# A one-core language-model tower: zero rows in sixteen transfers, smaller fill sources, softmax maxima by block transpose and two transfers, and two front steps on VectorE

## The chip, the cores and the metric

The kernel runs on one core of a Trainium2 chip. The metric is the device time of one execution in microseconds (us). Engines go by short names: PE is TensorE (PEld its weight loads), DVE is VectorE, ACT is ScalarE, POOL is GpSimd and SP is SyncE, which here only issues transfers. A line number such as L970 is a line of the kernel before.

## The reference

Tokens (2048, width 128) pass two layers. The part that matters here is the front of the first layer and its attention:

```python
emb = jnp.take(W.T, x, axis=0) + b + pe                    # token table, positions
h = layer_norm(x); k, v, r = (time_shift(h, tm) @ W + b)   # time mixing
rec = recurrence(decay, first, k, v)                       # a scan over the tokens
x = x + 0.5 * (jnp.tanh(r) * rec @ Wo + bo)
x = x + 0.5 * (jnp.tanh(cr) * (gelu(ck) @ Wcv + bcv))      # channel mixing
scores = jnp.einsum('bqhd,bkhd->bhqk', q, k) / jnp.sqrt(HD) # 8 heads of 16, 2048 keys
attn = jax.nn.softmax(scores, axis=-1)
o = jnp.einsum('bhqk,bkhd->bqhd', attn, v) @ Wo + bo
# then 8 experts, one chosen for each token (argmax), and a second layer
```

The choice of an expert for each token is carried out with a table of 2944 slots of 512 bytes in device memory: rows of tokens are scattered into it, and slots without a token must hold zeros.

## The kernel before

**The front** works on four chunks of 512 tokens. For each chunk POOL gathers token rows (`gather`), DVE adds the positions and takes the statistics (`embedded`), POOL forms the reciprocal deviations (`rstd`), ACT normalizes (`normed0`), PE transposes (`channels1`), DVE mixes neighbours (`mixed`), PE multiplies (`keys1`, `values1`, `receptance`), DVE scans (`recurrent`), POOL multiplies the scan's result by the gate (`gated_rec`), and PE forms the output (`mixed_out`). Channel mixing (`mixed2`, `hidden1`, `values2`) and the projections to queries, keys and values follow. Each engine has its program written out by hand, a list of such steps with a chunk number, and it goes through the list strictly in order; steps meet in semaphores only.

**The attention** has 16 units (`UNITS`): four query chunks of 512 by four pairs of heads. A unit needs the exact maximum of each query's scores first, since the maximum is subtracted inside the score matmul: the stacked operands `QE` (queries) and `KST` (keys) have 16 more rows for each head, which are ones in `KST`; in `QE` two of them hold the negated maximum as a high and a low part, and the others are zero. So for each unit 32 matmuls (L1473, `max_scores`) write a bank each of scores, and 32 DVE reductions (L970, `maxes`) take their maxima. Then 16 steps k follow, with two score matmuls (L1562, `scores`), two exponentials on ACT (L724) and eight small matmuls with the values (L1575, `weigh`). The max matmuls of the next unit are interleaved one for one with the score matmuls of this one, `LEAD` = 2 * `AHEAD` + 1 = 11 of them ahead. When a unit's 32 maxima are complete, DVE negates and splits them (`negated`, L1028 to L1033) into `AM`; PE spreads them over the queries with four matmuls (`with_max`, L1608) into a bank of the ring of three score banks, and ACT copies two groups of 16 rows from it into `QE` (`max_rows`, L692 and L693).

**SP's queue** carries, in order: the inputs and front weights; the fills of the stacks (`stack_set`), which copy ones from the first 16 partitions of `V` (four transfers of 256 KB) and zeros from `AM`; the later weights; the stacks of queries and keys; then for each unit u, once its first score matmul can go, five small transfers for the next unit's `QE` and five for the second next unit's `QM`. In unit 0 they are followed by 4 MB of expert weights (L342, L343), and in unit 3 by one transfer that writes all 2944 slots from one row of zeros (L348). POOL waits for it (L469) before it scatters, after the attention.

## Time and profile before

| | us |
|---|---|
| median of 3 runs | 966.74 |
| lowest, highest | 966.16, 971.09 |
| the profiled execution: its own time | 968.36 |
| the profiled execution: span of its trace | 966.5 |

All readings below come from the one profiled execution. Times are from the start of its span; what lies around the span is 1.86 us. "idle before" names what an engine waited for ahead of a group, and the chain of waits follows the last instruction back to what released each step.

### The profile page before, as it was taken

What the parts mean: (1) busy time and instruction counts of PE and PEld (TensorE: products, weight loads), DVE (VectorE), ACT (ScalarE), POOL (GpSimd) and SP (SyncE); (2) the same over time, 40 slices, a digit from 0 to 9 for tenths busy, and PEclk for the clock granted to TensorE, in tenths of its full rate; (3) what the DMA queues carried; (4) which work ended last, traced back from release to release, by engine and by line L of the source; (5) the groups of instructions that cost most, each with busy time, mean ns of one, the idle gap of its engine ahead of it and who ended that gap; (6) DMA issues with size and microseconds to landing.
All of it is one profiled execution on the core that took longest, in us unless ns stands there. A gap on an engine that the chain in (4) does not pass through costs nothing.

```text
span 966.5 us, 15593 instructions
## 1 busy us (share of the span) xinstructions
PE 741.8 (77%) x5603; PEld 395.9 (41%) x5603; DVE 689.1 (71%) x2196; ACT 478.9 (50%) x937; POOL 173.3 (18%) x176
## 2 busy tenths in 40 slices
PE   0467989999269999999999645943907569788997
PEld 0233444333124334333433435941605545554553
DVE  4696578999349999999992272427499999541566
ACT  1484513888348898888888403731303124333000
POOL 6844120000001000000000041036103314313000
PEclk9799965999779999999999856975756567757999
DMA  8300217302530000001020002110000000100000
GB/s 154 100 1 1 52 33 180 110 17 32 33 32 18 18 18 17 23 21 26 17 76 23 1 30 82 34 47 22 2 0 2 2 1 3 41 4 1 11 12 22
DMA packets 23949, 31.84 MB, mean 33 GB/s; under 512 B 5744, under 2 KB 17280, under 8 KB 22848
## 3 DMA queue, kind: packets, MB, share of 16 engines
q1 hardware_dynamic: 22336, 27.70, 12.9%
q0 software_dynamic: 1536, 3.15, 1.4%
q8 instruction: 44, 0.72, 0.3%
q14 instruction: 33, 0.27, 0.1%
HBM read 16.60 MB, written 5.11 MB: 22 GB/s over the span
## 4 chain that ended last, share of the span: by engine, by line
PE 56%; DVE 25%; issue 7%; POOL 6%; ACT 4%; DMA 2%; ACTq 0%; DVEq 0%; POOLq 0%
PE banks L1575 13%; PE banks L1562 11%; PE banks L1900 6%; PE banks L1473 5%; DVE s_mq L970 5%; DVE s_normed L1269 3%; DVE s_normed L1275 3%; PE banks L1712 2%; PE banks L1721 2%; PE banks L1363 2%; DVE s_w_rwkv L1278 2%; DVE s_w_rwkv L1264 2%; DVE s_w_rwkv L1272 2%; POOL s_vals L477 2%; POOL slots_in L472 2%
## 5 line engine op out<-in xcount | busy, mean ns | idle before, releaser
L970 DVE TENSOR_REDUCE s_mq<-banks 128x1 f32<-128x512 f32 x512 | 316.4, 682 | 46.1 <-PE banks L1473 44.3
L1473 PE MATMUL banks<-s_kstack,s_qmax 64*128 64x512 f32 x512 | 203.9, 481 | 30.4 <-issue 26.6
L724 ACT ACTIVATE s_probs<-banks 128x512 f32<-128x512 f32 x344 | 185.8, 597 | 60.2 <-PE banks L1562 47.7
L1562 PE MATMUL banks<-s_qexp,s_kstack 64*128 64x512 f32 x512 | 191.6, 457 | 0.5
L1562 PEld LDWEIGHTS banks<-s_qexp,s_kstack 64*128 64x128 f32 x512 | 78.5, 187 | 107.7 <-ACT s_probs L724 62.1
L1575 PE MATMUL banks<-s_probs,s_vals 128*32 128x256 f32 x1376 | 110.7, 394 | 1.6 <-ACT s_scratch L699 0.3
L1473 PEld LDWEIGHTS banks<-s_kstack,s_qmax 64*128 64x128 f32 x512 | 83.6, 194 | 50.1 <-issue 29.5
L724 ACT ACTIVATE s_scratch<-banks 128x512 f32<-128x512 f32 x168 | 90.8, 597 | 15.5 <-PE banks L1562 9.7
L1363 PE MATMUL banks<-s_ident,s_scratch 128*128 128x128 f32 x160 | 34.3, 375 | 82.8 <-POOL s_scratch L505 33.7
L1363 PEld LDWEIGHTS banks<-s_ident,s_scratch 128*128 128x128 f32 x160 | 25.5, 191 | 93.9 <-POOL s_scratch L505 34.5
L465 POOL TENSOR_TENSOR s_scratch<-s_scratch,s_normed 128x512 f32<-128x512 f32 x3 | 3.8, 1281 | 304.2 <-ACT s_scratch L714 304.2
L1900 PE MATMUL banks<-s_vals,s_scratch 128*128 128x512 f32 x128 | 57.5, 608 | 0.0
L1575 PE MATMUL banks<-s_scratch,s_vals 128*32 128x256 f32 x672 | 54.6, 397 | 0.5
L1575 PEld LDWEIGHTS banks<-s_probs,s_vals 128*32 128x32 f32 x1376 | 27.6, 108 | 56.3 <-ACT s_probs L724 30.2
L1900 PEld LDWEIGHTS banks<-s_vals,s_scratch 128*128 128x128 f32 x128 | 24.6, 195 | 30.2 <-issue 29.8
L1363 PE MATMUL banks<-s_ident,s_normed 128*128 128x128 f32 x48 | 10.4, 365 | 34.4 <-DVE s_normed L880 32.0
L811 ACT ACTIVATE s_probs<-banks 128x512 f32<-128x512 f32 x16 | 9.5, 598 | 48.3 <-PE banks L1363 48.3
L498 POOL TENSOR_TENSOR s_scratch<-s_scratch,s_probs 128x512 f32<-128x512 f32 x16 | 22.0, 1373 | 41.1 <-ACT s_probs L803 41.1
L1346 DVE TENSOR_SCALAR s_scratch<-banks,s_cw 128x128 f32<-128x128 f32 x32 | 9.8, 346 | 25.9 <-PE banks L1900 25.9
L505 POOL TENSOR_TENSOR s_scratch<-s_scratch 128x2048 f32<-128x2048 f32 x3 | 13.5, 4513 | 74.2 <-DVE s_scratch L1283 74.2
L477 POOL DMA_INDIRECT s_vals<-slots_out,s_slot x16 | 15.5, 972 | 59.5 <-DMA slots_out<-s_scratch 55.2
L1349 DVE SCALAR_TENSOR_TENSOR s_scratch<-banks,s_cw,s_scratch 128x128 f32<-128x128 f32 x96 | 26.1, 342 | 0.0
(281 smaller groups left out, 1238.1 us busy)
## 6 DMA issues: line engine op xcount, KB each, us to landing
s_scratch<-in_moe_w SPq DMA_DIRECT2D x2, 2048.0 KB, 11.3
slots_in<-in_zrow SPq DMA_DIRECT2D x1, 1472.0 KB, 46.4
slots_out<-s_scratch SPq DMA_DIRECT2D x11, 128.0 KB, 1.8
s_scratch<-in_pe SPq DMA_DIRECT2D x1, 1024.0 KB, 4.8
s_kstack<-s_vals SPq DMA_DIRECT2D x4, 256.0 KB, 10.0
s_qmax<-s_qhi SPq DMA_DIRECT2D x16, 64.0 KB, 1.9
s_qmax<-s_qlo SPq DMA_DIRECT2D x32, 32.0 KB, 2.0
s_qmax<-s_qhi SPq DMA_DIRECT2D x32, 32.0 KB, 2.0
```

Source lines behind the costliest of these rows:

```text
L477: pool.indirect_dma_start(V[:, t * D:(t + 1) * D], None, ys, bass.IndirectOffsetOnAxis(ap=slot[:, t:t + 1], axis=0)).then_inc(emb_in[c], 16)
L498: pool.tensor_tensor(sl, sl, PB[:, k * CT:(k + 1) * CT], ALU.mult).then_inc(s["hsw_ready"], 1)
L724: act.activation(prob(m)[:, h, :], ring(score_slot(u, k, h)), ACT.Exp, scale=HD ** -0.5).then_inc(s["ring_out"], 1)
L970: dve.tensor_reduce(mq[:, 2 * t + h, kq:kq + 1], mbank(m), AX.X, ALU.max).then_inc(s["mxr_done"], 1)
L1269: did(dve.match_replace(W[:, r, :], t8[:, 0, r, :], ns[:, r, :], NEG))
L1275: did(dve.match_replace(W[:, r, :], t8[:, 1, r, :], W[:, r, :], NEG))
L1349: ins = dve.scalar_tensor_tensor(dst, src, cw[:, g, e:e + 1], dst, ALU.mult, ALU.add)
L1363: ins = pe.transpose(dst[:, t * P:(t + 1) * P], src(t), ID[:, :])
L1473: pe.matmul(mbank(m), QM[u % 2][head_rows(h), t * P:(t + 1) * P], KST[head_rows(h), u % PAIRS, kq * CT:(kq + 1) * CT], start=True, stop=Tr ...
L1562: pe.matmul(ring(r), KST[head_rows(h), u % PAIRS, k * P:(k + 1) * P], QE[u % 2][head_rows(h), :], start=True, stop=True, tile_position=(64 ...
L1575: ins = pe.matmul(B[6][g:g + 32, 0:CT // 2].rearrange("p (a n) -> p a n", n=P), valh(k, 2 * j + h), tiles, start=k == 0, stop=k == TILES - ...
L1900: ins = pe.matmul(B[b0 + half], S[c][:, (2 + k) * CT + t * P:(2 + k) * CT + (t + 1) * P], wex[:, k, half * CT:(half + 1) * CT], start=k == ...
```

## The change

- The zero rows of the slot table go out in 16 transfers of 184 rows, one behind the other transfers of each attention unit, instead of one transfer in unit 3.
- The fills of the stacks come from a new 128 x 2 x 128 tile `FILL` (ones and zeros, the source repeated by a step of zero), and are issued behind the later weights. `V` gets ones in its second half only.
- The maxima: `negated` splits into a 128 x 32 `AM`, and one DVE block transpose (32 x 32 blocks) writes `AMT`. SP copies `AMT` to device memory, waits, and copies two rows for each head into `QE`, with two transfers. `with_max` on PE, the two copies on ACT and their slot in the ring of score banks are gone. `QE`'s other rows are filled with zeros once.
- `AHEAD` is 8 (LEAD 17), and `negated` comes ahead of `normalize` and the norm of the last chunk in each unit.
- `normed0` moves from ACT to DVE and `gated_rec` from POOL to DVE, and the hand-written orders of PE, ACT, DVE and POOL in the front, and of the first unit's maxima, are changed around them.

The diff, cut to its core (some indentation is cut too; the other lines of the hand-written orders are of the same kind):

```diff
-AHEAD = 5
+AHEAD = 8
...
-IDR = sb("identr", [P, P], f32r)
-AM = sb("amax", [P, TPC, P], f32r)
+AM = sb("amax", [P, 2, 2, 2, TPC], f32r)
+AMT = sb("amaxT", [P, 2, 32], f32r)
...
-    return 2 * TILES + (u >= 1) + late + (u + 1 < UNITS)
+    return 2 * TILES + (u >= 1) + late
-    return 1 + sum(unit_slots(v) for v in range(u))
+    return sum(unit_slots(v) for v in range(u))
...
-    extra = (u >= 1 and k > 3) + (late and k > 10) + (late and k > 12) + (u + 1 < UNITS and k > 13)
+    extra = (u >= 1 and k > 3) + (late and k > 10) + (late and k > 12)
...
     sp.dma_start(ID[:, :], A["ident"]).then_inc(s["w_misc"], 16)
     sp.dma_start(bckc[:, :], A["bckc"]).then_inc(s["w_misc"], 16)
     sp.dma_start(wr, A["w_rwkv"]).then_inc(s["w_rwkv"], 16)
-    sp.wait_ge(s["ones_ready"], 1)
-    for g in range(2):
-        r = slice(64 * g + 32, 64 * g + 48)
-        for i in range(2):
-            sp.dma_start(KST[r, 2 * i:2 * i + 2, :].bitcast(f32),
-                         V[0:16, :].rearrange("p (j t) -> p j t", j=2)).then_inc(s["stack_set"], 16)
-            sp.dma_start(QM[i][r, :].bitcast(f32),
-                         AM[0:16, :, :].rearrange("p t n -> p (t n)").bitcast(f32)).then_inc(s["stack_set"], 16)
     sp.wait_ge(emb_in[CHUNKS - 1], 16 * TPC)
     sp.dma_start(wck, A["w_ck"]).then_inc(s["w_ck"], 16)
...
+    sp.wait_ge(s["ones_ready"], 1)
+    ones = FILL[0:16, 0, :].unsqueeze(1).to_broadcast([16, PAIRS * TILES, P])
+    zeros = FILL[0:16, 1, :].unsqueeze(1).to_broadcast([16, 2 * TPC, P])
+    for g in range(2):
+        r = slice(64 * g + 32, 64 * g + 48)
+        sp.dma_start(KST[r, :, :].bitcast(f32).rearrange("p j (k n) -> p (j k) n", n=P), ones).then_inc(s["stack_set"], 16)
+        sp.dma_start(QMS[r, :, :].bitcast(f32).rearrange("p i (k n) -> p (i k) n", n=P), zeros).then_inc(s["stack_set"], 16)
+        sp.dma_start(QES[r, :, :].bitcast(f32).rearrange("p i (k n) -> p (i k) n", n=P), zeros).then_inc(s["stack_set"], 16)
...
+    def max_rows(u):
+        sp.wait_ge(s["nm_ready"], u + 1)
+        sp.wait_ge(s["stack_set"], 96)
+        rows = ys[(u % 2) * 32:(u % 2) * 32 + 32, :].rearrange("r (x b) -> (r x) b", b=32)
+        sp.dma_start(rows, AMT[:, u % 2, :].bitcast(f32)).then_inc(s["mx_out"], 16)
+        sp.wait_ge(s["mx_out"], 16 * (u + 1))
+        for h in range(2):
+            sp.dma_start(QE[u % 2][64 * h + 32:64 * h + 34, :].bitcast(f32).rearrange("l (t i b) -> l t i b", i=4, b=32),
+                         rows.rearrange("(i z h l t) b -> z h l t i b", i=4, h=2, l=2, t=TPC)[0, h]).then_inc(qe_in[u % 2], 16)
...
+    max_rows(0)
             query_stack(u + 2, QM[u % 2], qm_in[u % 2])
+        if u + 1 < UNITS:
+            max_rows(u + 1)
-        if u == 3:
-            sp.dma_start(xs, A["zrow"].to_broadcast([XS, D])).then_inc(s["xs_zero"], 16)
+        sp.dma_start(xs[u * XS // UNITS:(u + 1) * XS // UNITS, :],
+                     A["zrow"].to_broadcast([XS // UNITS, D])).then_inc(s["xs_zero"], 16)
...
-        pool.wait_ge(s["rec_ready"], c + 1)
-        pool.wait_ge(s["tr_ready"], c + 1)
-        pool.tensor_tensor(S[0][:, ch(c)], S[3][:, ch(c)], S[4][:, ch(c)], ALU.mult).then_inc(s["z_ready"], 1)
-    pool.wait_ge(s["w_pe"], 32)
-    step(pool.tensor_scalar(rowv("bo"), rowv("bo"), 0.5, None, ALU.mult))
+    pool.wait_ge(s["w_pe"], 32)
+    step(pool.tensor_scalar(rowv("bo"), rowv("bo"), 0.5, None, ALU.mult))
+    halved_bias(0)
-    gated_rec(0)
-    halved_bias(0)
+    halved_bias(1)
-    gated_rec(1)
-    halved_bias(1)
+    halved_bias(2)
-    gated_rec(2)
-    gated_rec(3)
-    halved_bias(2)
+    residual1(2)
-    residual1(2)
+    residual1(3)
-    residual1(3)
...
-    pool.wait_ge(s["xs_zero"], 16)
+    pool.wait_ge(s["xs_zero"], 16 * UNITS)
...
-    def normed0(c):
-        act.wait_ge(s["ln_rstd"], c + 1)
-        normed(c, tokv(0), H, 1, RB, s["xh_ready"])
...
-        if c == 0:
-            act.wait_ge(s["stack_set"], 128)
...
-    normed0(0)
     channels1_out(0)
-    once_normed(0)
     gate_out(0)
     value_out(0)
-    normed0(1)
+    once_normed(0)
+    receptance_out(0)
     channels1_out(1)
-    receptance_out(0)
     once_normed(1)
-    normed0(2)
+    channels1_out(2)
     gate_out(1)
-    channels1_out(2)
     value_out(1)
...
-    def max_rows(u):
-        act.wait_ge(s["qe_done"], u + 1)
-        act.activation(QE[u % 2][32:48, :], ring(qexp_slot(u))[32:48, :], ACT.Copy)
-        act.activation(QE[u % 2][96:112, :], ring(qexp_slot(u))[96:112, :], ACT.Copy).then_inc(s["ring_out"], 1)
...
-    max_rows(0)
...
-            if k == 13 and u + 1 < UNITS:
-                max_rows(u + 1)
...
-    step(dve.memset(AM[:, :, :].bitcast(f32), 0.0))
-    dve.memset(V[:, :], 1.0).then_inc(s["ones_ready"], 1)
+    step(dve.memset(AM[:, :, :, :, :].bitcast(f32), 0.0))
+    step(dve.memset(FILL[:, 1, :], 0.0))
+    dve.memset(FILL[:, 0, :], 1.0).then_inc(s["ones_ready"], 1)
+    step(dve.memset(V[:, T:2 * T], 1.0))
+    step(dve.memset(h2T[:, 0:1], 0.0))
...
+    def normed0(c):
+        dve.wait_ge(s["ln_rstd"], c + 1)
+        normed(0, c, tokv(0), H, RB, s["xh_ready"])
...
-        dve.tensor_tensor(v, v, S[6][:, ch(c)], ALU.add).then_inc(s["rec_ready"], 1)
+        did(dve.tensor_tensor(v, v, S[6][:, ch(c)], ALU.add))
+    def gated_rec(c):
+        dve.wait_ge(s["tr_ready"], c + 1)
+        settle()
+        dve.tensor_tensor(S[0][:, ch(c)], S[3][:, ch(c)], S[4][:, ch(c)], ALU.mult).then_inc(s["z_ready"], 1)
...
+            dve.wait_ge(s["mix2_ready"], CHUNKS)
...
     step(dve.memset(S[6][:, 0:1], 0.0))
+    normed0(0)
     embedded(1)
     mixed(0)
+    normed0(1)
     embedded(2)
     recurrent(0)
+    gated_rec(0)
+    embedded(3)
     mixed(1)
-    embedded(3)
+    normed0(2)
     mixed_in(0)
+    normed0(3)
     mixed(2)
     recurrent(1)
+    gated_rec(1)
     mixed(3)
-    dve.wait_ge(s["stack_set"], 128)
-    step(dve.memset(h2T[:, 0:1], 0.0))
     mixed2(0)
     mixed_in(1)
     recurrent(2)
+    gated_rec(2)
     recurrent(3)
+    gated_rec(3)
+    mixed_in(2)
     mixed2(1)
-    mixed_in(2)
+    mixed_in(3)
     gated2(0)
-    mixed_in(3)
     residual1(0)
     gated2(1)
     mixed2(2)
+    residual1(1)
     query_low(0)
...
-    maxes(0, 0, TPC)
     query_low(2)
     key_low(2)
     values(2)
+    maxes(0, 0, 2 * TPC)
     query_low(3)
-    maxes(0, TPC, 2 * TPC)
     key_low(3)
+    maxes(0, 2 * TPC, 3 * TPC)
     values(3)
-    maxes(0, 2 * TPC, 4 * TPC)
+    maxes(0, 3 * TPC, 4 * TPC)
...
         step(dve.tensor_reduce(nm[:, :], mq[:, :, :], AX.X, ALU.max, negate=True))
-        if u >= 1:
-            dve.wait_ge(s["qe_done"], u)
-        nmv = nm[:, :].rearrange("p (t h) -> p t h", h=2)
-        step(dve.tensor_copy(AM[:, :, 32::64], nmv))
-        dve.tensor_tensor(AM[:, :, 33::64], nmv, AM[:, :, 32::64].bitcast(f32), ALU.subtract).then_inc(s["nm_ready"], 1)
+        if u >= 2:
+            dve.wait_ge(s["mx_out"], 16 * (u - 1))
+        nmv = nm[:, :].rearrange("p (t h) -> p h t", h=2)
+        hi, lo = AM[:, 0, :, 0, :], AM[:, 0, :, 1, :]
+        step(dve.tensor_copy(hi, nmv))
+        step(dve.tensor_tensor(lo, nmv, hi.bitcast(f32), ALU.subtract))
+        dve.transpose(AMT[:, u % 2, :].bitcast(f32), AM[:, :, :, :, :].rearrange("p z h l t -> p (z h l t)").bitcast(f32)).then_inc(s["nm_ready"], 1)
...
         if more:
-            maxes(u + 1, AHEAD, AHEAD + 3)
-        if more:
-            maxes(u + 1, AHEAD + 3, AHEAD + 8)
+            maxes(u + 1, AHEAD, 16)
+            negated(u + 1)
         if u >= 1:
             normalize(u - 1)
         if u >= PAIRS and u % PAIRS == 1:
             stats3(u // PAIRS - 1)
         if u >= PAIRS and u % PAIRS == 2:
             normed3(u // PAIRS - 1)
-        if more:
-            maxes(u + 1, AHEAD + 8, 16)
-            negated(u + 1)
         if u + 2 < UNITS:
             maxes(u + 2, 0, AHEAD)
...
     values1(0)
+    channels1(1)
     receptance(0)
-    channels1(1)
     mixed_out(0)
     keys1(1)
     channels1(2)
     values1(1)
+    channels1(3)
     receptance(1)
-    channels1(3)
     keys1(2)
     values1(2)
     receptance(2)
     channels2(0)
+    keys1(3)
     mixed_out(1)
...
     queries(2)
+    keys(2)
+    values(2)
     pe.wait_ge(s["h2T_ready"], CHUNKS)
     pe.wait_ge(s["h1_ready"], CHUNKS)
     pe.wait_ge(s["tr_ready"], CHUNKS)
-    pe.wait_ge(s["stack_set"], 128)
+    pe.wait_ge(s["stack_set"], 96)
     pe.wait_ge(qm_in[0], 80)
     first_maxes(0)
-    keys(2)
-    values(2)
     channels4(3)
+    first_maxes(1)
     queries(3)
     keys(3)
-    first_maxes(1)
+    first_maxes(2)
     values(3)
-    first_maxes(2)
     first_maxes(3)
-    pe.wait_ge(s["identr_ready"], 1)
...
-    def with_max(u):
-        pe.wait_ge(s["nm_ready"], u + 1)
-        bank = ring(qexp_slot(u))
-        ring_free(qexp_slot(u))
-        for t in range(TPC):
-            ins = pe.matmul(bank[:, t * P:(t + 1) * P], AM[:, t, :], IDR[:, :], start=True, stop=True)
-        ins.then_inc(s["qe_done"], 1)
-    with_max(0)
-    pe.wait_ge(s["ring_out"], qexp_slot(0) + 1)
-    pe.wait_ge(qe_in[0], 80)
+    pe.wait_ge(qe_in[0], 112)
...
-            if k == 13 and u + 1 < UNITS:
-                with_max(u + 1)
-            pe.wait_ge(s["ring_out"], qexp_slot(u + 1) + 1)
-            pe.wait_ge(qe_in[(u + 1) % 2], 80 * ((u + 1) // 2 + 1))
+            pe.wait_ge(qe_in[(u + 1) % 2], 112 * ((u + 1) // 2 + 1))
```

## Rows read from the trace of the kernel before

**Rows 1.** The page's slices: DMA share in 40 equal slices, tenths.
```profile
DMA  8300217302530000001020002110000000100000
```
**Rows 2.** Three stretches: busy of PE, PEld, DVE, ACT, POOL, clock, DMA share, GB/s.
```profile
10.00:15.00 5.00, 0.00 (x0) 0.00 (x0) 2.12 (x5) 0.00 (x0) 3.48 (x4) 1.00 1.06 113
60.00:80.00 20.00, 15.89 (x40) 6.93 (x40) 19.19 (x31) 9.98 (x17) 11.71 (x9) 0.91 0.00 0
100.00:120.00 20.00, 19.30 (x70) 9.80 (x68) 9.69 (x23) 10.81 (x20) 3.59 (x7) 1.00 0.23 52
```
**Rows 3.** Timeline of the front on DVE: start, us, line, operation, idle before.
```profile
24.56 0.69 DVE L894 TENSOR_TENSOR s_resid<-s_resid,s_scratch 128x512 f32<-128x512 f32 x1 [7.62 <-DMA s_resid<-in_emb,s_idx]
...
132.86 0.75 DVE L948 SCALAR_TENSOR_TENSOR s_qlo<-banks,s_vec,s_qhi 128x512 fp32r<-128x512 f32 x1 [3.64 <-ACT s_qhi L626]
```
**Rows 4.** Timeline of the front on PE.
```profile
42.70 2.07 PE L1396 MATMUL banks<-s_w_rwkv,s_scratch 128*128 128x128 f32 x8 [5.90 <-POOL s_scratch L421]
```
**Rows 5.** DMA issues by line: count, KB each, us from issue to landing.
```profile
s_scratch<-in_moe_w SPq DMA_DIRECT2D x2, 2048.0 KB, 11.3
slots_in<-in_zrow SPq DMA_DIRECT2D x1, 1472.0 KB, 46.4
slots_out<-s_scratch SPq DMA_DIRECT2D x11, 128.0 KB, 1.8
```
**Rows 6.** DMA issues of 16 to 40 us alone.
```profile
s_resid<-in_emb,s_idx POOLq DMA_INDIRECT x8, 2.7
```
**Rows 7.** Timeline of SP's queue around unit 3.
```profile
230.03 0.59 SPq L348 DMA_DIRECT2D slots_in<-in_zrow  x1
245.11 5.87 SPq L297 DMA_DIRECT2D s_qexp<-s_qhi  x1
```
**Rows 8.** The chain of waits in order of time, attention: start, us, what.
```profile
249.32 26.04 issue
...
359.35 0.59 PE banks L1608 x4
...
360.51 0.43 PE banks L1562
360.94 0.23 PE banks L1473 x2
...
361.17 0.57 PE banks L1575 x8
```
**Rows 9.** Timeline of DVE in the attention.
```profile
238.76 0.18 DVE L1028 TENSOR_REDUCE s_nm<-s_mq 128x8 f32<-128x32 f32 x1
...
288.67 0.18 DVE L1028 TENSOR_REDUCE s_nm<-s_mq 128x8 f32<-128x32 f32 x1
...
330.29 1.11 DVE L880 TENSOR_SCALAR s_normed<-s_scratch,s_mv,s_ra 128x128 f32<-128x128 f32 x4
...
335.54 6.66 DVE L970 TENSOR_REDUCE s_mq<-banks 128x1 f32<-128x512 f32 x11
...
356.36 0.19 DVE L1028 TENSOR_REDUCE s_nm<-s_mq 128x8 f32<-128x32 f32 x1
...
356.88 0.69 DVE L970 TENSOR_REDUCE s_mq<-banks 128x1 f32<-128x512 f32 x1
...
373.55 0.19 DVE L1039 RECIPROCAL s_oden<-s_scratch 128x8 f32<-128x8 f32 x1
373.78 0.29 DVE L1041 TENSOR_TENSOR s_scratch<-s_scratch,s_oden 128x128 f32<-128x128 f32 x1
377.69 0.18 DVE L1028 TENSOR_REDUCE s_nm<-s_mq 128x8 f32<-128x32 f32 x1
...
401.69 0.19 DVE L1028 TENSOR_REDUCE s_nm<-s_mq 128x8 f32<-128x32 f32 x1
```
**Rows 10.** Timeline of ACT, last unit.
```profile
516.27 0.59 ACT L692 ACTIVATE s_qexp<-banks 16x512 fp32r<-16x512 f32 x1
...
519.72 2.08 ACT L724 ACTIVATE s_probs<-banks 128x512 f32<-128x512 f32 x4 [0.17 <-PE banks L1562]
```

37 lines of the change are left out of this document (15 added, 22 removed).

## The prediction

> **What bounds the kernel now.** I read the slices first. The DMA share is near full in the first slice, and it is up again in slices 10 and 11, in the middle of the attention, where nothing heavy should move [rows 1]. The chain of waits says what happened there: from 249.32 it holds 26.04 us in which the engine waited for nothing that the profile shows [rows 8]. SP's queue gives the cause. The zero rows are issued at 230.03, and the next transfers, the stack of unit 4's queries, take 5.87 us to issue from 245.11 on instead of the usual 0.59 [rows 7]; the zero rows need 46.4 us to land [rows 5]. The price shows in DVE's timeline: from one L1028 to the next an undisturbed unit takes 377.69 - 356.36 = 21.33 us, this one 288.67 - 238.76 = 49.91, which is 28.6 us more [rows 9].
>
> Then the undisturbed unit. PE's chain has steps of 0.43 + 0.23 + 0.57 = 1.23 us, and 0.59 us for the four matmuls that spread the maxima [rows 8]. DVE needs 6.66 / 11 = 0.605 us for a maximum, so 19.4 us for 32, then 356.88 - 356.36 = 0.52 for `negated` and 0.48 for `normalize`: 20.4 of 21.33 [rows 9]. PE and DVE are nearly equal, with PE slightly ahead as the bound.
>
> Last the front. The DMA engines are full (share 1.06) between 10 and 15 us at only 113 GB/s [rows 2], and DVE waits 7.62 us for the second chunk's token rows [rows 3]. PE stands 5.90 us ahead of `mixed_out(0)` because POOL's product comes behind a gather [rows 4]. Between 60 and 80 DVE is busy 19.19 of 20 us; between 100 and 120 PE is, 19.30 of 20 [rows 2].
>
> **The change part by part.**
>
> *Zero rows.* One piece is a sixteenth: 46.4 / 16 = 2.9 us [rows 5]. It is issued behind the handover of the maxima, some 5 us before the next unit's first score, and the `QM` stack behind it is needed only 7 steps (some 9 us) into that unit. Three times as long it would still be covered; without cover it costs its own length. The stall goes: -28.6 us. I know nothing that keeps part of it, except the rival on the handover below.
>
> *Maxima.* PE loses 0.59 us a unit, ACT two copies of 0.59 [rows 8, 10]. DVE gains one block transpose of 128x32, which no row shows: at least nothing, at most the 0.69 us of an elementwise 128x512 operation [rows 3]; I take 0.2, as the operations on 128x8 beside it (0.18 to 0.19) [rows 9]. A unit then needs 20.6 us on DVE and 21.33 - 0.59 = 20.74 on PE, so 20.8 instead of 21.33. Of the 14 unit intervals after the first, three hold a chunk's projection and statistics and take 401.69 - 377.69 = 24.00 [rows 9]; with `negated` early they may lose 1 us each. 14 x 0.5 + 1 = -8 us; the ends are 0 (the ring or ACT keeps the pitch) and -12.
>
> *Handover.* SP now blocks on `nm_ready` and on its own first transfer. Queued behind it are the zero rows and the next unit's stacks, which wait for that unit anyway. The path: transfer out 1.8 us (as `slots_out` [rows 5]), second load issued 0.6 us after the first [rows 7], in 2.7 us (as the gathers in a quiet stretch [rows 6]), with DVE's transpose and waits some 6 us. The maxima of the next unit are complete after step 8 of 16, so 7.3 steps of 1.3 us, 9.5 us, are there. Hidden, with 3.5 us to spare.
>
> *AHEAD 8.* Six more max matmuls run before the first score matmul, at DVE's 0.61 us [rows 9], and DVE's total is the same. But after DVE's last maximum, 3 more steps remain. Without max matmuls a step takes (2.08 + 0.17) / 2 = 1.12 us [rows 10]: +3.4; ACT's two copies in that stretch go: -1.2. Together +2.2 us (0 to +4).
>
> *First unit.* `keys` and `values` of chunk 2 come ahead of the first maxima, which fills DVE's idle 3.64 us [rows 3] partly: -2. PE spreads nothing and ACT copies nothing before the first score, but SP hands over only behind the last key stacks: another -2. Ends 0 and -6 for both. The 4 MB of expert weights now go behind the second handover, some 10 us later, need 11.3 us [rows 5], and with the small transfers behind them reach the point where unit 1 needs its `QM` stack: +2 (0 to +5).
>
> *Front.* The fills of 1 MB leave the first 20 us, so the second chunk's rows, which DVE awaits until 24.56, can land as in a quiet stretch, 2.7 us behind their issue [rows 3, 6]; of the wait of 7.62 us I take 6 as gone. DVE is then next. `gated_rec` on DVE comes at once behind the scan, which ends PE's 5.90 us [rows 4]. Against that DVE takes 4 x 1.11 us of normalizing [rows 9] and 4 x 0.69 of products [rows 3], 7.2 us, in a stretch where it is nearly full [rows 2]; ACT is relieved and POOL does less. Followed chunk by chunk, `mixed2(0)` comes some 5 us earlier and `hidden1(1)` some 6, and from there PE is the bound and keeps it. -6 us; the ends are 0 (DVE takes all back) and -12 (both waits gone in full).
>
> Sum: -28.6 - 8 + 2.2 - 4 + 2 - 6 = -42.4. The span 966.5 becomes 924.1, and with the 1.86 us around it 926.0. The profiled execution was 1.6 us above the median, so against the median it is 924.4. I say 925.
>
> *A rule beside it.* The handover's loads have 2 as their outermost size, the zero pieces 184. The Trainium skill (DMA: Bandwidth & Descriptors, section Why a DMA increments its semaphore by 16 and not by 1) says that such a transfer is spread over the largest number of engines up to 16 that divides both outermost sizes, here 2 and 8. By that a piece takes 5.8 us instead of 2.9, still covered; for the loads it speaks for the second rival below. No row of before shows a load of this shape.
>
> **The rivals.**
>
> *The front gives nothing.* DVE becomes its bound with 7.2 us more work [rows 2]. For it: 19.19 of 20 us busy. Against it: DVE waits 7.62 us earlier on. Time 925 + 6 = 931, and 935 if DVE loses time besides.
>
> *The handover is late*, which is the one that ends on the other side. The two loads move 64 pieces of 128 bytes. A row of the zero transfer cost 46.4 us x 16 / 2944 = 0.25 us on one engine [rows 5]. If 32 such pieces go one after another on each of two engines, that is 8.1 us more, the path is some 14 us instead of 6, and every unit starts some 4 us late: 15 x 4 = +60, so 985. It decides from a path of 9.5 us on, and cancels the whole gain at 9.5 + 42.4 / 15 = 12.3. Against it: the zero rows are written in device memory, all from one row; gathers of 128 rows each land in 2.7 us [rows 6]. In between lie 935 to 960. The Trainium skill's rule above is this rival's.
>
> *The pitch stays.* ACT's ring or PE's other small work keeps 21.33 us. Then 925 + 8 = 933.
>
> *The pieces stall.* If each piece holds SP's issue as the whole did [rows 7], for over 9 us, each unit waits for its `QM` stack; at 12 us it is 15 x 3 = +45, so 970.
>
> **How the numbers follow.** Chances: forecast 0.68 (its own range 914 to 935), front 0.12, pitch 0.08, handover 0.09 (half of it above 971), pieces 0.03. The range for 8 in 10 is 912 to 938: it takes in the first and third rival and the ends of the forecast that are likely together. No change that can be told, within 0.5% of 966.7, is 962 to 971.6. That leaves faster 0.93, same 0.02, slower 0.05.
>
> **What would show it.** No hole in slices 10 and 11, and no issue of a stack above 1 us. L1028 (or what takes its place) every 20.8 us; PE waiting for DVE's maxima rather than for ACT. The first score matmul of each unit without a wait for SP's loads, their landing below 4 us. The second chunk's `embedded` before 20 us; the first unit's maxima complete some 8 us earlier than before. After the attention, nothing changed. The prediction is wrong if a new wait stands at each unit's first score matmul, or if DVE in 30 to 75 us is full and PE still waits for it.

## The result, and the profile after

The changed kernel takes 933.91 us (median of 4 runs, 931.59 to 936.33) against 966.45 (median of 4, 958.85 to 971.09): a ratio of 0.967, 95% interval 0.960 to 0.974. The profiled execution took 934.67 us, its span 932.4 against 966.5, so 34.1 us less where 42.4 were forecast. The time lies inside the range of 912 to 938, 9 us from the number. So the question for the experiments was which terms of the sum were missed, and whether they were missed for the reasons of one of the rivals.

The page of the changed kernel, slices and DMA issues (the columns are those of [rows 1] and [rows 5]):

```profile
DMA  3520215511111111111121030110000000100000
...
s_scratch<-in_moe_w SPq DMA_DIRECT2D x2, 2048.0 KB, 11.1
slots_in<-in_zrow SPq DMA_DIRECT2D x16, 92.0 KB
...
slots_out<-s_amaxT SPq DMA_DIRECT2D x16, 16.0 KB, 1.4
```

The first slice has fallen from near full to 0.3, and slices 10 and 11 hold nothing unusual. SP's queue around unit 4, where the kernel before stalled [rows 7], in the changed kernel (start us, us of issue, line, transfer):

```profile
234.62 0.32 SPq L314 DMA_DIRECT2D slots_out<-s_amaxT  x1
236.89 1.36 SPq L317 DMA_DIRECT2D s_qexp<-slots_out  x2
238.30 0.69 SPq L358 DMA_DIRECT2D slots_in<-in_zrow  x1
243.57 0.57 SPq L295 DMA_DIRECT2D s_qexp<-s_qhi  x1
```

The handover is written out, read back and followed by one zero piece, and the stacks behind it are issued in 0.6 us each, not 5.87. VectorE's timeline of the same stretch, to be laid beside [rows 9]:

```profile
233.75 0.19 DVE L1028 TENSOR_REDUCE s_nm<-s_mq 128x8 f32<-128x32 f32 x1
...
234.18 0.17 DVE L1034 TENSOR_TENSOR s_amax<-s_nm,s_amax 128x8 fp32r<-128x8 f32 x1
234.38 0.21 DVE L1035 STREAM_TRANSPOSE s_amaxT<-s_amax 128x32 f32<-128x32 f32 x1
...
234.93 19.55 DVE L966 TENSOR_REDUCE s_mq<-banks 128x1 f32<-128x512 f32 x32
254.51 0.19 DVE L1028 TENSOR_REDUCE s_nm<-s_mq 128x8 f32<-128x32 f32 x1
...
276.98 0.19 DVE L1028 TENSOR_REDUCE s_nm<-s_mq 128x8 f32<-128x32 f32 x1
```

From L1028 to L1028 is 20.76 us, and within it VectorE never waits: 32 maxima in one run of 19.55 us, and 1.2 us for the rest. The block transpose costs 0.21 us. TensorE has no slack either, as the windows of one plain unit in the kernel before and in the changed kernel say (stretch and length in us, then the busy us and instructions of TensorE, its weight loads, VectorE, ScalarE and GpSimd, TensorE's granted clock, the DMA share and GB/s):

```profile
356.36:377.69 21.33, 21.18 (x202) 8.51 (x198) 20.51 (x38) 18.99 (x38) 0.00 (x0) 1.00 0.09 21
233.75:254.51 20.76, 20.61 (x198) 7.89 (x196) 20.44 (x38) 17.93 (x35) 0.00 (x0) 1.00 0.13 27
```

TensorE's busy time fell by 0.57 us, and so did the unit. In both kernels it is 0.15 us short of the whole unit; VectorE was 0.8 us short and is now 0.3. So in a plain unit both engines are now close to full.

Two places in the changed kernel cost more than forecast. First unit 2, in the chain of waits (start us, us, what):

```profile
150.57 3.84 DMA slots_out<-s_amaxT
154.42 0.70 SPq L317
155.18 1.89 DMA s_qexp<-slots_out
157.11 0.79 PE banks L1559
...
184.32 5.80 DMA s_qmax<-s_qhi
190.16 0.49 PE banks L1471
```

The first three rows are the handover of unit 0, the only one for which TensorE waits in the whole stage. The row at 184.32 is the last part of unit 3's query stack, which needs 5.80 us to land, with 4 MB of expert weights issued 12 us ahead of it in the same queue, at 172.41 and 172.79 (e3 below tests this). VectorE then waits three times:

```profile
190.69 0.69 DVE L966 TENSOR_REDUCE s_mq<-banks 128x1 f32<-128x512 f32 x1 [0.65 <-PE banks L1471]
192.44 1.29 DVE L966 TENSOR_REDUCE s_mq<-banks 128x1 f32<-128x512 f32 x2 [1.06 <-PE banks L1471]
194.45 13.81 DVE L966 TENSOR_REDUCE s_mq<-banks 128x1 f32<-128x512 f32 x22 [0.72 <-PE banks L1471]
```

Second, the front of the changed kernel, VectorE:

```profile
17.56 1.17 DVE L866 TENSOR_SCALAR s_scratch<-s_resid,s_mv,s_rab 128x128 f32<-128x128 f32 x4 [3.06 <-POOL s_nbias L412]
18.59 0.68 DVE L880 TENSOR_TENSOR s_resid<-s_resid,s_scratch 128x512 f32<-128x512 f32 x1
...
54.82 0.68 DVE L923 TENSOR_TENSOR s_scratch<-s_vals 128x512 f32<-128x512 f32 x1
...
72.78 0.66 DVE L923 TENSOR_TENSOR s_scratch<-s_vals 128x512 f32<-128x512 f32 x1
...
115.16 0.69 DVE L937 SCALAR_TENSOR_TENSOR s_resid<-banks,s_resid 128x512 f32<-128x512 f32 x1 [0.18 <-PE banks L1361]
```

The second chunk's embedding addition (L880) runs at 18.59 instead of 24.56 [rows 3], and no longer waits for its rows but behind `normed0(0)`, which waits 3.06 us for GpSimd's rstd. The last row, the residual addition of the last chunk, marks the end of the front; in the kernel before it stands at 118.79. So the front gained 3.6 us there, not 6. A milestone further ahead is `hidden1(1)` on TensorE, which waits for VectorE's `mixed2(1)`; in the kernel before and in the changed kernel:

```profile
78.42 3.89 PE L1412 MATMUL banks<-s_scratch,s_w_rwkv 128*128 128x512 f32 x8 [2.11 <-DVE s_scratch L930]
```

```profile
34.30 2.08 PE L1394 MATMUL banks<-s_w_rwkv,s_scratch 128*128 128x128 f32 x8 [5.34 <-DVE s_scratch L911]
...
74.95 3.89 PE L1410 MATMUL banks<-s_scratch,s_w_rwkv 128*128 128x512 f32 x8 [1.53 <-DVE s_scratch L925]
```

The row at 34.30 is `mixed_out(0)`. It waits 5.34 us, now for VectorE's product; in the kernel before it waited 5.90 us for GpSimd's [rows 4].

All kernels are compared below by the same milestones of their profiled executions, in us. "Unit n" is the start of L1028 (or its counterpart) for that unit, when its maxima are complete; "clock" is TensorE's mean granted clock from `hidden1(1)` to the front's last addition. The stretch from the scatter of the slots to the end was changed in no kernel.

| kernel | `hidden1(1)` | clock | front's last addition | unit 0 | unit 1 | unit 15 | scatter | span | scatter to end |
|---|---|---|---|---|---|---|---|---|---|
| before | 78.42 | 0.96 | 118.79 | 150.95 | 174.62 | 513.06 | 565.11 | 966.5 | 401.4 |
| changed | 74.95 | 0.96 | 115.16 | 146.02 | 168.43 | 475.79 | 531.86 | 932.4 | 400.5 |
| e1 pieces only | 77.75 | 0.96 | 117.97 | 146.50 | 170.17 | 480.13 | 534.39 | 934.8 | 400.4 |
| e2 one transfer | 74.27 | 0.96 | 114.74 | 145.83 | 166.70 | 507.84 | 562.64 | 963.3 | 400.7 |
| e3 split weights | 74.67 | 0.92 | 116.27 | 147.00 | 169.37 | 470.45 | 525.26 | 929.3 | 404.0 |
| e4 front before | 73.57 | 1.00 | 112.70 | 146.67 | 167.95 | 470.76 | 525.69 | 926.8 | 401.1 |
| e5 gate on GpSimd | 76.56 | 0.96 | 117.22 | 147.65 | 169.10 | 476.65 | 531.56 | 935.4 | 403.8 |
| e6 norm on ScalarE | 78.16 | 0.89 | 121.09 | 152.00 | 174.52 | 479.05 | 533.95 | 935.0 | 401.1 |
| e7 early fills | 81.22 | 1.00 | 120.18 | 150.98 | 173.33 | 477.98 | 532.89 | 937.0 | 404.1 |
| e8 AHEAD 6 | 74.44 | 0.92 | 116.16 | 147.01 | 172.15 | 477.67 | 532.34 | 936.4 | 404.1 |
| e9 first order | 74.61 | 0.92 | 116.25 | 146.06 | 169.40 | 473.89 | 528.81 | 929.5 | 400.7 |
| e10 spread | 74.55 | 1.00 | 113.52 | 144.25 | 166.59 | 470.37 | 526.32 | 927.1 | 400.8 |
| e11 late fills | 73.48 | 1.00 | 112.62 | 142.42 | 165.73 | 475.71 | 528.59 | 929.9 | 401.3 |
| e12 together | 74.84 | 1.00 | 113.98 | 143.85 | 165.85 | 466.22 | 522.56 | 924.9 | 402.3 |

Two columns say how far such rows carry. The last one is the same work in every kernel and differs by 3.7 us. And the changed kernel's front stands, unchanged, in e2, e3, e8, e9 and e10 too, where the last addition runs anywhere from 113.52 to 116.27; the mean of the six is 115.35.

Most of that spread is TensorE's clock. The windows from `hidden1(1)` to the last addition in e10, the changed kernel and e3:

```profile
74.55:113.52 38.97, 34.31 (x114) 16.65 (x114) 18.90 (x53) 23.46 (x44) 10.28 (x20) 1.00 0.12 28
```

```profile
74.95:115.16 40.21, 35.89 (x114) 17.60 (x114) 18.99 (x54) 23.48 (x44) 10.25 (x20) 0.96 0.12 27
```

```profile
74.67:116.27 41.60, 37.28 (x114) 18.37 (x114) 18.91 (x54) 23.47 (x44) 10.23 (x20) 0.92 0.12 26
```

The same instructions take 38.97 us at a granted clock of 1.00, 40.21 at 0.96 and 41.60 at 0.92. With the front of the kernel before this stretch takes 39.1 us at 1.00 (e4, e11, e12) and 40.2 to 40.4 at 0.96 (e1 and the kernel before). So the two fronts need the same time behind `hidden1(1)`, and what the changed front wins or loses has to be read there: 74.27 to 74.95 in the six executions, 74.58 in the mean.

### The profile page after: what moved, and what is told of

The parts are those of the page before. It is cut to its first block, busy times and chain, and to the rows that moved or that the text cites. A ratio compares the mean times of both kernels' runs of the same rounds, so it can differ in the third digit from the quotient of the medians.

```text
span 932.4 us, 15508 instructions
## 1 busy us (share of the span) xinstructions
PE 734.1 (79%) x5539; PEld 388.5 (42%) x5539; DVE 692.9 (74%) x2233; ACT 454.1 (49%) x889; POOL 169.3 (18%) x172
## 4 chain that ended last, share of the span: by engine, by line
PE 56%; DVE 27%; POOL 5%; issue 4%; DMA 3%; SPq 2%; ACT 2%; ACTq 0%; DVEq 0%; POOLq 0%
PE banks L1572 14%; PE banks L1559 11%; PE banks L1883 6%; PE banks L1471 5%; DVE s_mq L966 3%; DVE s_normed L1267 3%; DVE s_normed L1273 3%; PE banks L1695 2%; PE banks L1704 2%; PE banks L1361 2%; DVE s_w_rwkv L1276 2%; DVE s_w_rwkv L1262 2%; DVE s_w_rwkv L1270 2%; POOL s_vals L479 2%; POOL slots_in L474 2%
## 5 line engine op out<-in xcount | busy, mean ns | idle before, releaser
L1471 PE MATMUL banks<-s_kstack,s_qmax 64*128 64x512 f32 x512 | 200.7, 480 | 12.4 <-DVE s_mq L966 10.0
L1559 PE MATMUL banks<-s_qexp,s_kstack 64*128 64x512 f32 x512 | 188.2, 458 | 1.5 <-DMA s_qexp<-slots_out 1.5
L1361 PEld LDWEIGHTS banks<-s_ident,s_scratch 128*128 128x128 f32 x160 | 25.6, 192 | 89.7 <-POOL s_scratch L507 34.5
L1572 PEld LDWEIGHTS banks<-s_probs,s_vals 128*32 128x32 f32 x1376 | 27.7, 109 | 60.5 <-ACT s_probs L709 35.5
L1883 PEld LDWEIGHTS banks<-s_vals,s_scratch 128*128 128x128 f32 x128 | 24.6, 195 | 30.1 <-issue 29.8
```

What stands on the lines that cost most here:

```text
L1361: ins = pe.transpose(dst[:, t * P:(t + 1) * P], src(t), ID[:, :])
L1471: pe.matmul(mbank(m), QM[u % 2][head_rows(h), t * P:(t + 1) * P], KST[head_rows(h), u % PAIRS, kq * CT:(kq + 1) * CT], start=True, stop=Tr ...
L1559: pe.matmul(ring(r), KST[head_rows(h), u % PAIRS, k * P:(k + 1) * P], QE[u % 2][head_rows(h), :], start=True, stop=True, tile_position=(64 ...
L1572: ins = pe.matmul(B[6][g:g + 32, 0:CT // 2].rearrange("p (a n) -> p a n", n=P), valh(k, 2 * j + h), tiles, start=k == 0, stop=k == TILES - ...
L1883: ins = pe.matmul(B[b0 + half], S[c][:, (2 + k) * CT + t * P:(2 + k) * CT + (t + 1) * P], wex[:, k, half * CT:(half + 1) * CT], start=k == ...
```

## The experiments

**e1, the pieces alone.** The kernel before, with nothing changed but the zero rows.

```diff
-                if u == 3:
-                    sp.dma_start(xs, A["zrow"].to_broadcast([XS, D])).then_inc(s["xs_zero"], 16)
+                sp.dma_start(xs[u * XS // UNITS:(u + 1) * XS // UNITS, :],
+                             A["zrow"].to_broadcast([XS // UNITS, D])).then_inc(s["xs_zero"], 16)
```

> The kernel before with one edit: the zero rows in 16 pieces. If the stall of 28.6 us in unit 3 is the one big transfer and nothing else, it goes in full: span 966.5 - 28.6 = 938, ratio to before 0.970, every unit interval (L1028 to L1028) at the old pitch of 21.33. If pieces cost something of their own (the rival on stalling pieces), intervals rise above 21.33 and the ratio lies between 0.975 and 1.

Measured: 937.06 us (median of 4, 936.36 to 938.45) against 968.01, ratio 0.968 (0.963 to 0.973). Behind the first two (23.67 and 21.47, as in the kernel before) every plain unit interval is 21.33 to 21.37 us, those with a projection, statistics or normalization are 24.01 and 22.36, as in the kernel before; the one of 49.91 is gone. The stall is worth 28.6 us, a piece costs nothing, and this one edit moves the measured time about as far as the whole change does. So the rest of the change nets to some 3 us by the medians (1 by the ratios) where I had forecast 14.

One more thing shows in it. Up to the first piece, behind unit 0, e1 is the kernel before instruction by instruction, and still its unit 0 is complete at 146.50, not 150.95. The front's last addition differs by 0.8 us only; the other 3.6 lie between it and unit 0. The windows of the two say where. The kernel before:

```profile
125.00:130.00 5.00, 3.44 (x14) 2.53 (x12) 2.71 (x5) 1.28 (x2) 2.02 (x3) 0.58 0.12 26
130.00:135.00 5.00, 4.93 (x7) 1.67 (x7) 1.18 (x2) 1.37 (x2) 0.75 (x1) 0.50 0.24 53
```

and e1:

```profile
125.00:130.00 5.00, 3.72 (x18) 2.25 (x19) 2.14 (x4) 1.81 (x4) 1.95 (x2) 1.00 0.16 35
130.00:135.00 5.00, 3.94 (x16) 1.96 (x14) 5.00 (x9) 0.58 (x1) 0.00 (x0) 1.00 0.19 43
```

In the one the granted clock fell to 0.50 (1.2 GHz) at 126 us, in the other at 135, after the same work. While it stood at 0.50 VectorE was busy 1.18 of 5 us, waiting for TensorE; at 1.00 it was busy all of them. The same program's first unit thus differs by nearly 4 us from one execution to the next, by the moment at which the clock falls, and a gain of the front of that size can't be read from unit 0's time in one pair of profiles. Nor, by the windows above, from the front's last addition, unless the granted clock ahead of it is the same.

**e2, the changed kernel with the single transfer.** The diff of e1 reversed.

> The changed kernel with the single zero transfer put back in unit 3. One theory: the stall comes back with its old size, span 932.4 + 28.6 = 961. The other: it comes back smaller, because the transfer is now issued later in the unit but the stacks behind it are needed earlier (or larger, since the handover of the next maxima also stands behind it): above 965 or below 955.

Measured: 965.51 us (one run). The interval of 22.46 becomes 57.95, so 35.5 us more. SP's queue in e2:

```profile
235.10 0.56 SPq L359 DMA_DIRECT2D slots_in<-in_zrow  x1
240.10 17.42 SPq L295 DMA_DIRECT2D s_qexp<-s_qhi  x1
257.56 5.91 SPq L296 DMA_DIRECT2D s_qexp<-s_qlo  x1
263.52 5.66 SPq L297 DMA_DIRECT2D s_qexp<-s_qhi  x1
```

With a fourth of 3.16 us they hold the queue for 32 us. The stall is dearer here than in the kernel before (35.5 against 28.6). What TensorE waits for is the query stack of the unit after the next:

```profile
283.15 0.79 PE L1471 MATMUL banks<-s_kstack,s_qmax 64*128 64x512 f32 x1 [32.67 <-DMA s_qmax<-s_qhi]
```

That stack stands ahead of the handover in the queue, so the handover, which I had named for a larger stall, is not what TensorE waits for. The place in the unit differs: the zero rows are issued 5.0 us ahead of the next stacks here and 15.1 us in the kernel before (230.03 and 245.11 [rows 7]). In both the queue is free again some 37 us after their issue, so here more of that time falls on the stacks. That this accounts for the whole of the 6.9 us was not tested.

**e3, the expert weights split.** The changed kernel; 2 MB each behind the handovers of units 0 and 1, the table one later.

```diff
-                    sp.dma_start(SS[:, 2 * SW:2 * SW + E0 * FF], A["moe_w2"]).then_inc(s["w_moe"], 16)
+                if u == 1:
+                    sp.dma_start(SS[:, 2 * SW:2 * SW + E0 * FF], A["moe_w2"]).then_inc(s["w_moe"], 16)
+                if u == 2:
                     sp.wait_ge(s["z_ready"], CHUNKS)
```

> The changed kernel with the 4 MB of expert weights in two halves, 2 MB behind the handover in unit 0 and 2 MB in unit 1, and the local bias in unit 2. If the third unit interval (24.20 us, 3.4 above its neighbours) is PE waiting for the QM stack behind the 4 MB, it falls to 20.8 and the span to 929. If something else sets it (the cold clock, the first steps), it stays.

Measured: 933.08 us (median of 4, 925.89 to 935.79), ratio 0.963 (0.956 to 0.969). The interval of 24.20 us becomes 20.78, so the weights behind one handover cost 3.4 us in the profiled execution (in e2 and e4 the same interval is 22.4 us, in e5 25.6, so 1.6 to 4.8 by the execution). The time alone does not tell the two kernels apart (933.08 and 933.91). This execution also shows the pitch with nothing in its way: its 14 intervals after the first add up to 301.1 us, those of the kernel before, without the stall, to 309.9. That is 8.8 us, and the forecast was 8.

**e4, the front as before.** The changed kernel with both steps back (`gated_rec` on GpSimd, `normed0` on ScalarE) and the orders of the front on all engines as in the kernel before; the late fills stay, and so does the new order of the first unit.

```diff
-            def gated_rec(c):
-                dve.wait_ge(s["tr_ready"], c + 1)
...
+            def gated_rec(c):
+                pool.wait_ge(s["rec_ready"], c + 1)
...
-            def normed0(c):
-                dve.wait_ge(s["ln_rstd"], c + 1)
...
+            def normed0(c):
+                act.wait_ge(s["ln_rstd"], c + 1)
```

> The changed kernel with the whole front (orders, normed0 on ACT, gated_rec on POOL) as before; fills and first maxima as changed. The first unit's maxima completed 4.9 us earlier than before (146.0 against 151.0). If the front's steps and order give that, they complete here at about 149 to 150 and the span is 935 to 936. If only the fills and the order of the first maxima gave it, nothing moves: 932.

Measured: 934.0 us (median of 4, 928.59 to 940.91), ratio 0.967 (0.961 to 0.973), the changed kernel's own. Of the two outcomes expected, nothing moved: unit 0 is at 146.67 against 146.02, not at 149 to 150. The front's last addition runs at 112.70, which is 2.5 us earlier than in the changed kernel. The same front stands in e12 (113.98) and, but for the tile handling, in e11 (112.62): 113.10 in the mean of three, against 115.35 in the mean of six for the changed front. But 1.6 of these 2.2 us lie behind `hidden1(1)`, where the clock stood at 1.00 in all three and at 0.92 to 1.00 in the six. At `hidden1(1)` the means are 73.96 and 74.58, and the executions overlap (73.48 to 74.84, 74.27 to 74.95). From 30 us to there the granted clock was 0.80 to 0.85 in the three and 0.77 to 0.81 in the six, and within either front the execution with the higher clock was not clearly the earlier one (e12 came to 74.84 at 0.85, e4 to 73.57 at 0.80). So the two steps given to VectorE, with their orders, show no gain; a loss of 0.6 us is all that is left of the 2.2, and it is not clear of the spread. Whether the changed order has a part in the lower clock is not shown; it fell in this stretch in the kernel before and in e1 too, and did not in e7 and e10. Unit 0 is no earlier for this front (146.67): here VectorE waits 3.48 us for a key activation that ScalarE does behind `normed2(3)`, while the first unit's maxima stand behind it in the new order.

**e5 and e6, one step back at a time.** In e5 the product alone goes back to GpSimd, in e6 the normalization alone to ScalarE, each entered into the changed kernel's orders where the kernel before had it.

```diff
             gather(3)
+            gated_rec(0)
...
             halved_bias(2)
+            gated_rec(1)
```

> The changed kernel with gated_rec alone back on POOL. If the product on DVE is what brings the front forward, the first unit's maxima complete 3 us or more later than 146.0. If it costs DVE as much as it saves PE, no change within 1 us; if DVE is the front's bound, they complete earlier.

```diff
+            normed0(0)
             channels1_out(0)
...
             value_out(0)
+            normed0(1)
```

> The changed kernel with normed0 alone back on ACT. DVE loses 4 x 1.1 us of work and two waits for POOL (3.06 and 2.45 us). If DVE is what bounds the front now, maxima complete up to 3 us earlier than 146.0; if the shorter path from rstd to the transposes matters more, 1 to 3 us later.

Measured: 937.19 us for e5, with the last addition at 117.22, and 937.32 for e6, with it at 121.09 (one run each). Either step undone alone is later than with both on VectorE (115.16) and than with neither (112.70), and so it is at `hidden1(1)`: 76.56 and 78.16 against 74.58 and 73.96. Unit 0 comes at 147.65 in e5, 1.6 us late where 3 or more, or less than 1, were expected, and at 152.00 in e6, 6 us late where at most 3 were. The orders of the engines were made for one assignment, and a step was moved back without redoing them. So these two runs price my placement as much as the steps, and they don't say what one of the two steps is worth alone.

**e7, early fills.** The changed kernel with its fills issued ahead of the later weights again.

```diff
+            sp.wait_ge(s["ones_ready"], 1)
+            ones = FILL[0:16, 0, :].unsqueeze(1).to_broadcast([16, PAIRS * TILES, P])
...
             sp.wait_ge(emb_in[CHUNKS - 1], 16 * TPC)
             sp.dma_start(wck, A["w_ck"]).then_inc(s["w_ck"], 16)
```

> The changed kernel with the new fills issued where the old ones were, ahead of the later weights and in the middle of the gathers. If the gain of the front is the early landing of the token rows, DVE again waits some 6 us for the second chunk and the maxima complete 3 to 6 us later than 146.0. If not, no change.

Measured: 939.24 us (one run); the last addition at 120.18, so 5.0 us later than in the changed kernel, and unit 0 at 150.98, also 5.0. At `hidden1(1)` the difference is 6.3 us (81.22 against 74.95); the clock behind it was 1.00 in e7 and 0.96 in the changed kernel. The fills' place is worth 5 to 6 us in this front.

**e8, AHEAD 6.** The changed kernel with `AHEAD = 6`.

> The changed kernel with AHEAD 6 instead of 8 (LEAD 13). My price of AHEAD: 3 steps of 1.12 us at the end for 5 to 8, so 2 steps, -2.2 us here, as long as the handover stays hidden: maxima complete two steps later, which leaves some 7 us for a path measured at 5 us. Then 930. If the path is longer than it looks, every unit starts late and the span is above 934.

Measured: 936.18 us (median of 4, 932.98 to 938.69), ratio 0.967 (0.961 to 0.973). The 930 expected did not come, and three rows say why. The tail: from unit 15's maxima to the last `normalize` are 28.58 us in the kernel before (AHEAD 5), 31.43 in the changed one (8) and 29.18 here, so the tail's price is what was forecast (+2.85, forecast +2.2), and 2.2 us of it come back. But the first interval grows from 22.41 to 25.14, for TensorE in e8 gets to its first score matmul too soon and stands:

```profile
158.62 0.79 PE L1559 MATMUL banks<-s_qexp,s_kstack 64*128 64x512 f32 x1 [4.37 <-DMA s_qexp<-slots_out]
```

The extra maxima of AHEAD 8 cover the handover of unit 0, where the changed kernel waits 1.5 us. Third, the granted clock fell to 0.50 at 509 us, behind the last unit, and at 511.5 in the changed kernel, and the unchanged work up to the scatter took longer (25.5 us from the last `normalize` to the scatter, 24.6 in the changed kernel, 23.5 in e3 and in the kernel before).

**e9, the first unit's order as before**, in the changed kernel.

```diff
-            keys(2)
-            values(2)
             pe.wait_ge(s["h2T_ready"], CHUNKS)
...
             first_maxes(0)
+            keys(2)
+            values(2)
             channels4(3)
```

> The changed kernel with the order of its first unit as before: TensorE, VectorE and ScalarE take the first 8 maxima of unit 0 ahead of keys(2) and values(2) instead of behind them. Term of the prediction (-2 us for this order): from the last residual addition of the front to the completion of unit 0's maxima, 30.9 us with the change's order, becomes some 33, and the span grows by about 2. Rival, from the kernel before with 16 pieces, where that stretch was 28.5 us in the old order against 32.2 in the kernel before itself, with TensorE's granted clock falling to 0.50 at 135 us instead of 126: the order is worth nothing and the stretch goes with the moment the clock falls; then it is 28 to 32 us here, and the granted clock of 120 to 140 us tells which.

Measured: 931.75 us (one run). From the last addition to unit 0 are 29.8 us, with the change's front and order 30.4 to 31.1 in eight executions; but the first interval is 23.34 instead of 22.4, so unit 1 is complete at 169.40 beside e3's 169.37, with fronts that end alike (116.25 and 116.27). So the order shows no gain in this one execution.

**e10, the statistics spread.** The changed kernel.

```diff
+                if u + 2 < UNITS:
+                    maxes(u + 2, 0, 4)
                 if u >= PAIRS and u % PAIRS == 1:
                     stats3(u // PAIRS - 1)
                 if u >= PAIRS and u % PAIRS == 2:
                     normed3(u // PAIRS - 1)
                 if u + 2 < UNITS:
-                    maxes(u + 2, 0, AHEAD)
+                    maxes(u + 2, 4, AHEAD)
```

> The changed kernel with the statistics and the normalization of a finished chunk placed behind the first four maxima pairs of the next unit but one, instead of directly behind the negated maxima and the normalize step. Theory 1 (the 22.0 and 23.4 us intervals of the units with statistics come from VectorE stopping 2.5 us in one piece, longer than four score banks last, so that TensorE and ScalarE run dry): those intervals all become 21.95 or less and the 23.4 us of some executions no longer occurs, 1 to 4 us over the stage. Theory 2 (these units are bound by VectorE's sum of work, 1.3 us of statistics on top of 20.8): the intervals stay where they are, 21.8 to 22.5, wherever the work stands.

Measured: 929.38 us (one run). The intervals with statistics are 21.81, those with the normalization 21.65, in place of 21.95 (or 23.4) and 21.81. VectorE of the changed kernel in a unit that took 23.39 us:

```profile
365.15 0.86 DVE L857 BATCH_NORM_STATS2 s_st<-s_scratch 128x6 f32<-128x128 f32 x4
...
371.00 1.29 DVE L966 TENSOR_REDUCE s_mq<-banks 128x1 f32<-128x512 f32 x2 [0.41 <-PE banks L1471]
```

and of e10, in the unit with the first chunk's statistics (21.81 us):

```profile
276.36 4.87 DVE L966 TENSOR_REDUCE s_mq<-banks 128x1 f32<-128x512 f32 x8
281.14 0.86 DVE L857 BATCH_NORM_STATS2 s_st<-s_scratch 128x6 f32<-128x128 f32 x4
...
282.34 14.63 DVE L966 TENSOR_REDUCE s_mq<-banks 128x1 f32<-128x512 f32 x24
```

Placed behind eight maxima the statistics leave no gap. The 23.4 us don't occur in e10, nor in e12, which spreads the statistics too. But with the old place only three of nine executions have them (two intervals of three in the changed kernel and in e2, one in e5); e3, e4 and e6 to e9 show 21.95 throughout. The steady worth of the spreading is 0.15 us a unit; that it also prevents the 23.4 is not shown.

**e11, late fills alone.** The kernel before with the pieces and, of the front, only the fills in their new place and from the small tile.

```diff
-            sp.wait_ge(s["ones_ready"], 1)
-            for g in range(2):
...
             sp.dma_start(tri[:, :], A["tri"]).then_inc(s["w_d"], 16)
+            sp.wait_ge(s["ones_ready"], 1)
+            ones = FILL[0:16, 0, :].unsqueeze(1).to_broadcast([16, PAIRS * TILES, P])
```

> The kernel before with 16 zero pieces, and one step of the change in the front alone: the fills of the key and query stacks come from a small constant tile and are issued behind the weights of later stages instead of ahead of the second to fourth chunk's rows. Nothing else of the front, of the handover or of the pitch is changed. Theory (the fills are the whole of the front's gain, and the two steps given to VectorE cost 2.5 us of it): the second chunk's embedding addition runs at 15.0 us instead of 24.2, the last residual addition of the front at 112 to 113 us instead of 118.0, and unit 0's maxima complete 3 to 6 us earlier than 146.5, by when the clock falls. Rival (the front is bound by work on VectorE, ScalarE and GpSimd, rows that land earlier only wait): the last residual addition stays within 1.5 us of 118. Unit intervals stay 21.33 us.

Measured: 931.66 us (one run). VectorE in e11:

```profile
15.30 0.69 DVE L895 TENSOR_TENSOR s_resid<-s_resid,s_scratch 128x512 f32<-128x512 f32 x1 [1.25 <-DMA s_resid<-in_emb,s_idx]
...
55.42 0.69 DVE L929 TENSOR_TENSOR s_scratch<-s_vals 128x512 f32<-128x512 f32 x1
...
68.68 1.40 DVE L929 TENSOR_TENSOR s_scratch<-s_vals 128x512 f32<-128x512 f32 x1 [0.49 <-ACT s_vals L605]
...
112.62 0.69 DVE L943 SCALAR_TENSOR_TENSOR s_resid<-banks,s_resid 128x512 f32<-128x512 f32 x1 [0.18 <-PE banks L1363]
```

The last addition is at 112.62, 5.4 us earlier than in e1 and 2.5 earlier than in the changed kernel's profile, and unit 0 at 142.42, the earliest of all. The clock has a part in that: it stood at 0.96 behind `hidden1(1)` in e1 and at 1.00 here. At `hidden1(1)` e11 is 4.3 us ahead of e1 (73.48 against 77.75) and 1.5 ahead of the changed kernel. The fills account for the whole of the front's gain. Laid beside these rows the changed kernel is 3.3 us late at the second chunk's addition (18.59 against 15.30), level at `mixed2(0)` (54.82 against 55.42), and late again at `mixed2(1)` (72.78 against 68.68), ahead of which its VectorE has taken the products of two more chunks and, in the changed order, one more residual of the time mixing. Of the steps I forecast, 5 us for `mixed2(0)` was right (60.36 became 54.82), but the fills alone gave it.

**e12, what the runs point to.** The changed kernel with e4's front, e9's order, e3's split and e10's spreading.

> What the runs so far point to, in one kernel: the changed kernel's 16 zero pieces, late fills and block-transpose handover, with the front's two steps back on ScalarE and GpSimd and the orders of the front and of the first unit as before, the 4 MB of expert weights split over units 0 and 1 with the table behind unit 2, and the spread statistics. If the gains add: the last residual addition of the front at 112.7 us, unit 0's maxima complete at 142.5 (146.0 in the changed kernel), the third interval 20.8 instead of 24.2 us, units with statistics 21.8 and 21.65, the last maxima complete near 465 us, a span near 921 and a time near 923 us, 1.2% under the changed kernel. Rival (what is won ahead of unit 1 is given back, because the handover of unit 0 then waits for the last key stacks, or because TensorE's granted clock falls earlier): the first interval grows by what the first maxima won, and the span stays at 925 or more.

Measured: 928.26 us (median of 6, 926.67 to 930.15) against 963.46 (median of 11), ratio 0.962 (0.959 to 0.965). The intervals are as expected (20.78 for the third, 21.81 and 21.65 with statistics), and unit 15 is complete 9.6 us ahead of the changed kernel, at 466.2 where 465 was expected. The time expected was 923: the stretch from unit 15 to the scatter took 56.3 us, not 54.9, and from there to the end 402.3 where 401 was taken, and unit 0 came at 143.85, not 142.5, with the granted clock at 0.50 from 118 to 125 us and again from 132 on. Of the ratios to the kernel before it is the lowest, with e3's 0.963 close to it; against the changed kernel's it differs by 0.5%, and the two intervals overlap.

## Why the prediction was right or wrong

The forecast's sign and its main mechanism hold; its time was 9 us too low. Each term of its sum against what was measured in the span:

| step | forecast | measured | from |
|---|---|---|---|
| stall of the zero rows | -28.6 | -28.6 | e1, and the interval of 49.91 |
| unit pitch, 14 intervals | -8 | -8.8, of which the changed kernel gave back 2.9 in two units | e3, and the intervals of 23.4 |
| AHEAD and tail | +2.2 | +2.85, and 1.2 of clock | e3, e8 |
| expert weights | +2 | +3.4 | e3 |
| front and first unit, to unit 1 | -6 - 4 | -6.2 | milestones |
| scatter to end | 0 | -0.9 | nothing was changed there |
| sum | -42.4 | -34.1 | span -34.1 |

*Zero rows, pieces, SP's issue.* As forecast in size and place. That the pieces might stall is refuted: the unit interval of e1 is 21.33 us with a piece in each, and the longest issue of a stack behind the first unit in the changed kernel is 1.86 us, at 403.87. I had said none above 1; the unit in which it falls took 21.81 us, like the others of its kind. Undisturbed stretches of the kernel before have issues up to 1.43 us. What a piece takes by itself no row shows, since the page gives no landing time for it.

*Pitch.* The plain unit is 20.76 to 20.8 us where 20.8 was forecast, TensorE's part 20.61 busy where 20.74 was taken, the block transpose 0.21 where 0.2 was, and the units with a projection go from 24.00 to 22.46, 1.5 us rather than 1. Part of that is moved, not won: the statistics now stand in the unit behind. The four units of a chunk together lose 2.0 us (24.00, 22.36, 21.34 and 21.33 became 22.47, 21.95, 21.81 and 20.79 in e3), 0.5 each. The rival that the pitch stays is refuted. The prediction's own rows left it open that TensorE is the bound: its steps and spreading add up to 16 x 1.23 + 0.59 = 20.3 us, VectorE's work to 20.4. The windows (21.18 busy of 21.33) bear it out. That VectorE has lost a free stretch and now pays for work that was free does not show: a chunk's normalization of 1.11 us made its unit 1.0 us longer before (22.36 against 21.33) and makes it 1.0 longer now (21.81 against 20.79). Where VectorE does other work for 2.5 us in one piece, five intervals of 27 took 1.5 us more still; why in these and not in the others is open.

*Handover.* Written at 234.62, 0.9 us behind L1028, read back from 236.89 on; the reading lands 1.9 us behind its issue where it can be seen (155.18), so some 5.8 us in all with the second load issued at about 237.6, where 6 was forecast, and the page puts 1.5 us of waiting on it in the whole stage, at unit 0. The rival of a late handover is refuted. That price of 8.1 us for two engines taking 32 pieces each was worked out from the zero rows' 0.25 us a row, and the landing of 1.89 us shows that it doesn't carry over. The Trainium skill's rule on the number of engines (DMA: Bandwidth & Descriptors, section Why a DMA increments its semaphore by 16 and not by 1) is not tested by this: no row read here shows over how many engines the loads were spread.

*Expert weights.* Right mechanism and place, 3.4 us for 2, inside its bounds of 0 to 5. In other executions it is 1.6 to 4.8.

*AHEAD.* Confirmed by e8 for the tail. What the forecast left out is the other side: the same maxima cover the first handover; with two pairs fewer the first interval is 2.7 us longer.

*First unit and front.* This is where the forecast failed. It had 10 us up to unit 1, with "`mixed2(0)` comes some 5 us earlier and `hidden1(1)` some 6, and from there PE is the bound and keeps it". `mixed2(0)` came 5.5 us earlier (60.36 to 54.82); `hidden1(1)` came 3.5 earlier (78.42 to 74.95), the last addition 3.6, unit 0 4.9 and unit 1 6.2. Behind `hidden1(1)` the step held: 40.37 and 40.21 us to the last addition. The failing step is the netting of the two moved steps. The product on VectorE was to end TensorE's 5.90 us at `mixed_out(0)`; 5.34 us of wait stand there still, for VectorE. The 7.2 us of added VectorE work were taken as covered, and between 30 and 75 us VectorE is busy 41.90 of 45 us (36.23 before) while TensorE waits 13.2 us for it. That is the second of the two signs that the prediction named for being wrong. With the fills alone `hidden1(1)` stands at 73.48 (e11), 4.9 us ahead of the kernel before, so the steps added nothing to it. This is the first rival's mechanism (VectorE becomes the front's bound), and the measured time, 933.9, lies in the 931 to 935 that I gave it; that it does is in part luck, for front and first unit make up only 3.8 of the 8.3 us that the sum was off.

The fills' 6 us were 4.3 (e1 to e11) to 6.3 (e7) at `hidden1(1)`. Of the first unit's 4 us, the stretch from the last addition to unit 1 shows 2.6 (55.83 to 53.27, at granted clocks of 0.63 and 0.65). The order, -2 of it, showed nothing (e9), and what the missing spreading gave, the other -2, was not separated.

*What no term held.* In e1 the unchanged front reached unit 1 4.5 us earlier than in the profile of the kernel before, by where the clock fell. My terms for the front were made against that profile. From the last addition to unit 1 e1 took 52.20 us at a granted clock of 0.74, less than the changed kernel's 53.27 at 0.65. Against e1 the whole of the changed front and first unit won 1.7 us, and against e1's median time the changed kernel won 3.2 of 937.1 us, with intervals of the two ratios that nearly coincide. How much of the 3 us (1 by the ratios) is the front's and how much the executions' was not separated; that would take profiles of several executions of each.

## What to carry to other kernels

A bulk transfer that nobody waits for is not free when it shares a queue with small ones that somebody does: cut it to pieces, one per unit of work, and look at who stands behind it in the queue. Before work is moved to an idle-looking engine, ask whether the wait in front of it goes away for another reason in the same change; here moving the fills out of the first 20 us freed VectorE of its wait, and the two steps given to it then only filled it. And before a few microseconds between two kernels are put down to a change, lay the granted clock of the same stretch beside them: here 2.2 us at the end of the front shrank to 0.6 once the stretch with an unlike clock was left out.

## What the runs showed of the hardware

- The moment at which TensorE's granted clock goes from 1.00 to 0.50 varied by 9 us between two executions with the same instructions up to there (126 and 135 us), and with it the first unit by 3.6 us. Across the kernels it first fell behind the front between 118 and 135 us, in most of them with 3.4 us or more at 1.00 again in between.
- It also falls inside the front. From `hidden1(1)` to the last addition the same steps took 39.0 to 39.1 us at a mean granted clock of 1.00 (five executions), 40.2 to 40.7 at 0.96 (five), 41.6 to 41.7 at 0.92 (three) and 42.9 at 0.89 (one).
- Two small transfers through device memory are cheap: 16 KB out in 1.4 us (3.84 behind a queue of key stacks), 128-byte pieces back in 1.9.
- A 32x32 block transpose of 128x32 on VectorE takes 0.21 us, little more than a copy of 128x8 (0.17).
- VectorE's elementwise 128x512 operation takes 0.69 us, and 1.64 us where GpSimd works on operands of that size at the same time, as one GpSimd row of the changed kernel and two of VectorE show:

```profile
48.13 1.26 POOL L427 TENSOR_TENSOR s_normed<-s_normed,s_rows 128x512 f32<-128x512 f32 x1 [0.95 <-ACT s_normed L565]
```

```profile
48.30 1.64 DVE L904 TENSOR_TENSOR s_scratch<-s_scratch 128x512 f32<-128x512 f32 x1
49.97 0.69 DVE L905 TENSOR_TENSOR s_scratch<-s_scratch 128x512 f32<-128x512 f32 x1
```

- A single transfer of 2944 rows of 512 bytes inside device memory, 46.2 us long, held the issue of the next four small transfers for 17.4, 5.9, 5.7 and 3.2 us (e2), and for 5.9, 6.2, 6.0 and 4.5 us in the kernel before. In both the queue was free again 37 to 38 us after the transfer's issue.
